# Both halves of the value products in one burst, behind all eight exponentials, with new tables of turns

## The diff under test

On TensorE, the turn ahead of each half and the waits for seven and for eight exponentials are gone; in their place one wait for all eight stands ahead of both halves, so the 16 products of a chain's layer (32 instructions) are emitted as one piece. Two turns a layer and chain are gone on TensorE, whose table is 64 digits shorter. The other engines' pieces are the same. All five tables are new: of each the first and the last line are shown.

```diff
 TURNS = {
     "PE": (
-        "0000100010001001221101010010132003121220002200232130223311013103131312131132210223102231302223132230"
+        "0000100010000011011120021100101001202122301213201122112132130332013223013223033221022132330130231233"
...
-        "103212132302302311303212010313021201200113002113232232233333"
+        "103323100320113213020322102313012331032021231320320311330021123031010100110032113232323233223322"
     "ACT": (
-        "0123000111220000032300000000311100111112111221102230022313212233222303130332211333022233112123033002"
+        "0123000111020020000020000013000113111113001121112202200211222232230331031212233033313332122312203300302"
...
-        "3322333223333333"
+        "2233322233223322"
     "DVE": (
-        "0000100000101012001000011121321211212121321231322302323203323202302303030333331100001110112200022212102"
+        "0000100000001001010001121111212121111123222203232232023232222330000033133133330330101011012200011212120"
...
-        "2323232003110222100013113303001112220011222333330101012223332233333232233333"
+        "3220302021110300331131000111001123232322330010113332223332223332223322332322"
     "POOL": (
...
-        "122111113322222333330001112220003330011111222000002211111333332222233333"
+        "012121113322222333330001112223330000011111222000002211111333333232323322"
     "SP": (
-        "0123012301230123012300112233"
+        "0123012301230123012300113322"

                 wait("v8")
+                wait("exp", TOK_HEADS)
                 for half in range(2):
-
-                    yield
-                    pe.wait_ge(sig["exp"][c], cnt.now("exp") + TOK_HEADS - 1 + half)
                     for t in range(TILES):
                         for j in range(4):
                             last = pe.matmul(by_turns[half][32 * j:32 * j + 32, 0:S], v8[c][:, t, 4 * half + j, :],
                                              pr[c][:, 4 * half + j, t * S:(t + 1) * S], start=(t == 0), stop=(t == 1),
                                              tile_position=(0, 32 * j), skip_group_check=True)
                     last.then_inc(sig["values"][c], 1)
-                cnt("exp", TOK_HEADS)
                 yield
                 wait("oT", 2)
```

More of the change, by code:

```diff
@@ new lines @@
+        "1200330010300213200320113112210113010301210232020201202121021312013110201233213032231032132023213230"
+        "2021321300313020033023030123001332110312110013110010021002223022301232112021101113123120212330212330"
+        "3232123323302012313200313020303203032013001320231130012211300121102020102201230232013021122310132210"
+        "1223103122333133230321031203123033303130312031323032130101302321302101201323123213213010231232010301"
+        "0023020031203013013012130211011121120202132132102210322300021303312303302332131131123203103321201222"
@@ new lines @@
+        "0020133233103203210320113123022310213133120320123213023023101303221010003103202310032100030211003201"
+        "0322331032102023001130022111100131213210233220323223013013311112131022133022132032133221330123021321"
+        "2030130202002100310303121011320101310102110023202301223320211323101313121313012031221332023130223301"
+        "2233123012032323100100203203020113001111212113013020203123200232233011220313102131011203312203120231"
+        "3223130223302331013212032031312002011300210013103101011221023120032221202102212101303102333113032323"
@@ L250 @@
+        "0231230212031322031323301233021023133232021031031032120120120312301232013201320130213201031232302301"
+        "3103100320011201100210022110322110321023021322130130232131233230303200013211013311031230221220210323"
+        "103323100320113213020322102313012331032021231320320311330021123031010100110032113232323233223322"
     ),
     "ACT": (
-        "0123000111220000032300000000311100111112111221102230022313212233222303130332211333022233112123033002"
-        "0000000000313100111131120111220011222221122203203312322310313333333212213300100230023300002000331001"
@@ L254 @@
[L254 to L262, removed]
-        "3322333223333333"
+        "0123000111020020000020013000113111113001121112202200211222232230331031212233033313332122312203300302"
@@ new lines @@
+        "0000130011000131130121123121101022002211222222002213130133233223313313321033200300002000300031110301"
+        "1113111231122023010211222222200122231130332332233133133320213030200000000003301211223311003221012231"
+        "1122211122200001122333333133133233320331101103202322003333112100121120232230300130013300120211121010"
+        "1133210223221220301332331330230213021013023012102003122311003230021321133311202211032330202200033100"
+        "3310002011001121003023012112223311031332221133322211333223322310120023300130020003000001111112130212"
@@ new lines @@
+        "1320231112332031312221333022330123221133022213133120320030020030001000111111111011230122133023230223"
+        "3110222333112220333022310123322331223030020300101101100110001112112023223311223300122233002122333113"
+        "3320032311202213332203210013101010311020001112200012123220311232012332233021333022133333220011003113"
+        "2222333301012010210021123223303013310122000200100113113201132222102201321330333321230103120310210321"
+        "0210032113230200322131100323130022111223332203301331001120001113000111000111001123013210332332223332"
@@ L281 @@
-        "3233102003010203213111121030322223112000032333002320301111011113301020202020010111212012121123333223"
-        "2323232003110222100013113303001112220011222333330101012223332233333232233333"
+        "0000100000001001010001121111212121111123222203232232023222330000033133133330330101011012200011212120"
+        "1022000033101021202102320313010313121212112113123123223232220220223330003003311333003030101131232133"
+        "3000222202110101001002200220101021033111111231321321312312121220203232323023202200033311333033103010"
@@ new lines @@
+        "3101332313233000222201201010101020202020002011133212212111312323223113212101101222222333000303033300"
+        "0303030303003311232333330011211202120200111111133121222332323232211133331223330003120001023000230302"
+        "3030300301110011010111111222122222221121212330301133321130302323020332320000200002011333101003110033"
+        "3301212110111112211231301212222330223222310312223303221333330000231032303312312003213111213100203022"
+        "2001310202033330303002200000111113113122010202021001212121112113300032322003233132123221200033333333"
@@ new lines @@
+        "3000111222111030320322110033322200333212001330100032223311121222113113131122312231310232103132323202"
+        "2023033330000011001111122303002222012301013103130320202021010302313003131111212132113213112123223322"
+        "3320330223232323330001010111110000011212133010202323230320301010102202120030123011301313012112121312"
+        "3132322322332233232222333030331100000111110000022111312321220023330310113010010212102021210303010310"
+        "1201313121222222223232322223333333333333001100010111012200020222113130201013131303011322222220021103"
@@ L283 @@
+        "3331330312232012012323323333000111000000011100111012221112222002202101212333200133303011323213213323"
+        "2222003333100100331130010320120010001111112112200020032123221211231302223130313322303222313303210233"
+        "3103321320000301201113211300223222231133330000223300001111011133120212020000000121211211213133213333"
+        "3220302021110300331131000111001123232322330010113332223332223332223322332322"
     ),
     "POOL": (
-        "0001112002233311022000330001111002212211221132333002233311330022000003311110022221111001222333322333"
@@ L286 @@
[L286 to L289, removed]
-        "122111113322222333330001112220003330011111222000002211111333332222233333"
+        "0001110022211333220000000331111001112222112223333002211333232300000001111330022221112221100223333113"
@@ new lines @@
+        "3300220033000111103302222111222112233003333300003300000112211211222111331122233223333333000001111122"
+        "2223003333000001111111223322222333330001110002220033300000111112222211111333332222233303300011223311"
+        "0022003300011110022221113332213213330022331122330000111100011100223322331122233300223311223300001111"
+        "0001112200223311332223323233001100110022101323002111220013133322222333330001001111222223333300110000"
+        "012121113322222333330001112223330000011111222000002211111333333232323322"
```

## What the kernel has to compute

```python
h = emb[x] + pos                                   # (8, 256, 64)
for l in range(4):
    q, k, v = (einsum('bsd,hdk->bhsk', h, w[l]) for w in (wq, wk, wv))   # 8 heads of 8
    w = softmax(einsum('bhsk,bhtk->bhst', q, k) / sqrt(8), axis=-1)
    att = einsum('bhst,bhtk->bhsk', w, v)
    h = layernorm(h + att @ wo[l] + bo[l], gamma[l], beta[l])
    h = layernorm(h + relu(h @ w1[l] + b1[l]) @ w2[l] + b2[l], gamma[l], beta[l])
```

## The kernel as it stood

| | |
|---|---|
| median of three runs | 910.46 us |
| time of the profiled execution | 910.14 us |
| span of the profile | 908.2 us |
| TensorE busy | 799.7 us (88%) |
| VectorE busy | 663.2 us (73%) |
| ScalarE busy | 538.1 us (59%) |
| GpSimd busy | 209.2 us (23%) |
| share of the last chain: TensorE, VectorE, ScalarE | 57%, 22%, 12% |
| mean granted clock of TensorE | 0.968 |

### Its profile

How to read it: one execution, slowest core, us unless ns; L and a number is a source line. 1 busy time by engine, 2 the same in 40 slices (tenths; PEclk the granted TensorE clock), 3 DMA queues, 4 the chain that set the end, 5 groups by cost and what they waited for, 6 DMA issues and landing times.

```text
span 908.2 us, 19345 instructions
## 1 busy us (share of the span) xinstructions
PE 799.7 (88%) x7208; PEld 573.3 (63%) x7208; DVE 663.2 (73%) x2460; ACT 538.1 (59%) x1206; POOL 209.2 (23%) x533
## 2 busy tenths in 40 slices
PE   1589899989999999899699989898899999989986
PEld 1357566666668886566455666666657888756653
DVE  5696969879676767747779588987868676676573
ACT  2387787868633335534668778786873423654464
POOL 6212223222312211102401222213232121110220
PEclk9999999999999999899899999999999999979969
DMA  6000000000000000000000000000000000000000
GB/s 201 3 1 2 1 1 2 1 1 2 1 2 2 2 1 1 1 2 1 4 4 8 1 2 1 2 1 2 1 2 2 2 2 1 1 1 1 1 1 12
DMA packets 3551, 6.41 MB, mean 7 GB/s; under 512 B 2777, under 2 KB 2921, under 8 KB 3201
## 3 DMA queue, kind: packets, MB, share of 16 engines
q1 hardware_dynamic: 2946, 4.67, 1.7%
q0 software_dynamic: 512, 0.53, 0.3%
HBM read 4.59 MB, written 0.52 MB: 6 GB/s over the span
## 4 chain that ended last, share of the span: by engine, by line
PE 57%; DVE 22%; ACT 12%; issue 4%; POOL 2%; DVEq 0%; ACTq 0%; POOLq 0%
PE both L591 6%; DVE nm L1214 5%; PE both L531 4%; ACT pr L951 4%; PE both L566 4%; PE both L785 4%; PE both L816 3%; PE both L540 3%; PE both L615 3%; PE both L524 3%; PE both L580 3%; PE both L681 2%; PE both L695 2%; ACT rT L939 2%; PE both L846 2%
## 5 line engine op out<-in xcount | busy, mean ns | idle before, releaser
L1214 DVE TENSOR_REDUCE nm<-both 128x2 f32<-128x512 f32 x256 | 168.0, 681 | 22.9 <-PE both L566 22.2
L951 ACT ACTIVATE pr<-both 128x512 f32<-128x512 f32 x256 | 142.5, 610 | 10.6 <-PE both L580 9.3
L566 PE MATMUL both<-rT 128*128 128x256 bf16 x512 | 93.7, 279 | 13.6 <-DVE nm L1214 5.7
L580 PE MATMUL both<-rT 128*128 128x256 bf16 x512 | 91.4, 274 | 10.1 <-ACT pr L951 6.6
L1457 POOL TENSOR_SCALAR var<-mv 128x2 f32<-128x2 f32 x104 | 23.0, 221 | 319.5 <-DVE mv L1126 187.2
L1458 POOL TENSOR_TENSOR rstd<-var,minus_half 128x2 f32<-128x2 f32 x120 | 84.7, 707 | 9.4
L531 PE MATMUL both<-resident,hT 128*128 128x64 f32 (+3 forms) x416 | 76.7, 308 | 6.0 <-ACT hT L917 4.8
L531 PEld LDWEIGHTS both<-resident,hT 128*128 128x128 f32 x416 | 62.8, 204 | 18.4 <-ACT hT L917 7.3
L917 ACT COPY hT<-both 64x256 f32<-64x256 f32 x120 | 44.0, 372 | 48.6 <-PE both L524 47.7
L566 PEld LDWEIGHTS both<-rT 128*128 128x128 bf16 x512 | 41.9, 100 | 47.1 <-DVE nm L1214 20.0
L939 ACT COPY rT<-both 64x1024 bf16<-64x1024 bf16 x64 | 64.3, 1005 | 10.1 <-PE both L540 8.9
(11 more groups left out here) (243 smaller groups left out, 2066.9 us busy)
## 6 DMA issues: line engine op xcount, KB each, us to landing
resident<-packed SPq DMA_DIRECT2D x1, 2728.0 KB
resident<-packed SPq DMA_DIRECT2D x1, 621.6 KB
pr<-packed SPq DMA_DIRECT2D x1, 512.0 KB
out<-s SPq DMA_DIRECT2D x8, 64.0 KB, 1.7
tokens<-table,ids POOLq DMA_INDIRECT x16
rT<-nmT SPq DMA_DIRECT2D x16, 4.0 KB
rT<-nmT SPq DMA_DIRECT2D x8, 1.0 KB
pr<-packed SPq DMA_DIRECT2D x1, 102.0 KB
```

What stands on the lines that cost most here:

```text
L566: last = pe.matmul(by_turns[n % 2][:, t * S:(t + 1) * S], qTa[c][:, n // 2, t * P:(t + 1) * P], kT[c][:, n // 2, n % 2, :], start=True, st ...
L580: last = pe.matmul(by_turns[n % 2][:, t * S:(t + 1) * S], kT[c][:, n // 2, n % 2, t * P:(t + 1) * P], qTb[c][:, n // 2, :], start=True, st ...
L951: eng.activation(pr[c][:, n, :], by_turns[n % 2][:], ACT.Exp, scale=TOK_HD ** -0.5).then_inc(sig["exp"][c], 1)
L1214: dve.tensor_reduce(nm[c][:].rearrange("p (t h) -> p t h", t=TILES)[:, :, n], by_turns[n % 2][:].rearrange("p (t s) -> p t s", t=TILES), X ...
```

## Forecast, written ahead of the run

The prediction took TensorE to bound the kernel in the token layers. From 910.5 us it took 1 for joining, added 0.5 for the later wait and took 3 for the tables: 907 us, range 899 to 916.

## Measured

The kernel now needs 1.7% more time.

The changed kernel takes 924.85 us, the median of four runs (923.82 to 929.02), against 909.97 us for the kernel before (909.11 to 911.93). The ratio is 1.0169, with a 95% interval of 1.0133 to 1.0205: slower by 14.9 us. The profiled execution took 925.4 us, with a span of 923.6 us at a mean granted clock of 0.964; the one before had 908.2 us at 0.968.

What follows compares the result with a forecast made beforehand.

Steps and rivals of the forecast that it cites:

- faster the likeliest: Whole kernel against the one before: faster 0.50, within 0.3% 0.23, slower 0.27.
- the new tables: End of the run: chains 2 and 3 alternate and cover each other's waits, saving 3 us of TensorE's 12.3 us idle.
- the held first half: Token layers, ahead of the products with the values: waiting for the last exponential adds 0.5 us, other chains covering the rest.
- strongest way to the other side: Middle of the layers: engines stall 1 to 2 us behind unready chains, held halves adding; some 915 us; slower had 0.27.
- the 0.7 us of idle time ahead of the products: TensorE's total idle time before the products with the values, cited with three ready chains for counting only 0.5 us.
- an upper bound: Added wait in the token layers: at most 0.61 us in each of 4 layers of 2 passes, 4.9 us on one chain.
- The joined halves: Products with the values on TensorE: joining 32 bursts saves at most 2.6 us, perhaps 1 us.

## Looking back

### Why the prediction was wrong

The prediction was 907 us, within 899 to 916, with faster the likeliest; the kernel took 924.85 us against 909.97. Two steps of its sum failed: it put the new tables at 3 us saved, and the held first half at 0.5 us, because the work of the other chains would cover the wait. Its strongest way to the other side, stalls from the new orders in the middle of the layers, is nearest to what happened, but stopped at 915 us.

**The main cause.** The kernel before was ordered around an early start of these products. The burst takes that start away, and the new tables hide the later wait only by an order whose second pass is longer. With the burst put into the old order and nothing else changed, the kernel took 933.85 us against 910.13, 23.7 us more. The change with its new tables took 14.9 us more, some 9 us less than that. In the changed kernel the loss goes with the order of the second pass: from its first exponential to the end of the run it takes 449.8 us instead of 429.4, 20.4 us more, less 5.0 us that the first pass had gained. With the new order in the second pass alone, the same stretch took 447.0 us, with the new order in the first pass alone 430.5. TensorE idles 49.3 us in it instead of 39.7, and 48.7 and 38.7 us in those two kernels. The other half of the 20.4 us is busy time, 400.5 us instead of 389.7, with 20 products more in the stretch and a granted clock of 0.94 instead of 0.96.

**The new tables: 3 us saved at the end was forecast, from a last chain that no longer ends alone.** This step failed. The end got no better: in the last 78 us TensorE was idle 14.4 us (78 - 63.56) instead of 12.3, at a granted clock of 0.84 instead of 0.89. What the tables do is hide the wait. In the new order, giving the first half its early wait back changed nothing, 924.54 against 924.85 us, and TensorE stood only 2.5 us ahead of the products in the changed kernel. The price is elsewhere. TensorE's wait for the maxima of the first scores rose from 5.7 to 12.1 us in all; in the second token layers it rose from 1.8 to 8.5 us, and was 7.7 us with the new order in the second pass alone and 1.8 with it in the first alone. The exponentials of the second pass ran from 473.8 to 679.4 us, 205.6 us instead of 198.6, and the stages behind the token layers stretched from 202 to 215 us, as the first chain reached them 17.8 us late and more of the work was still to do.

**The held first half: 0.5 us was forecast; in the old order it costs 20.5 us.** This step failed in its reason. With the first half waiting for eight exponentials instead of seven, and no other edit, the kernel took 931.13 us against 910.62. Three readings led astray. The prediction took the 0.7 us of idle time ahead of the products as a sign that a later wait would be covered too. That idle time was small because the wait was early: at one place the products began 0.52 us ahead of the end of the last exponential and hid it. With the later wait TensorE stood 16.2 us ahead of them in all, 16.1 us for the exponential. Next, it counted on the other three chains to fill the gap. In a given order they can't: the order of an engine is fixed by its table, so while one chain waits, the products of the others stand behind it. The Trainium skill, "Trainium Architecture — The Big Picture", section "Inside one NeuronCore", says that each engine has its own instruction stream and that engines are synchronized only through semaphores. The trace agrees, with 0.60 us at one place in which TensorE is idle between two pieces of work while it waits for the exponential.

Last, it gave an upper bound, 0.61 us in each of 4 layers of 2 passes along one chain, 4.9 us. On the bounding engine the gaps of all four chains count, since a gap in front of any chain delays all. But 32 x 0.61 = 19.5 us, an estimate from the exponential's mean duration, comes near the 20.5 us in part by chance: TensorE waited at 22 places, 16.1 us in all, 0.73 us on average and 1.85 us at the longest, where ScalarE had three copies for other chains between the seventh and the eighth exponential. The rest of the 20.5 us is mostly busy time, 4.8 us more (804.5 for 799.7) at a lower granted clock.

In the changed kernel the later wait did cost no more than the forecast 0.5 us, as far as the two medians (924.85 and 924.54 us) tell. That is luck and not the cover that was forecast: the new order hides the wait, and in the old one it cost 20.5 us.

**The joined halves: 1 us saved was forecast.** The products did get shorter, 61.5 us of busy time against 64.4. But with the turns joined and the old waits kept, the old order took 917.07 us against 910.62: 6.5 us slower, not 1 us faster. The likely reason, which no run isolates, is that a turn fewer leaves no place between the halves for the work of another chain.

**The clock.** The time withheld by it, 1 less the mean granted clock times the span, is 4.2 us more (33.2 against 29.1), so it can be at most that much of the 15.4 us between the two spans. The Trainium skill, "TensorE: Matmul & The Clock Gate", section "Terms", prices throttled time at the share of pulses that are held back. Two executions that differ little otherwise are in keeping with that: with the two old waits in the new order, the profiled one had a span of 917.2 us at 0.970, which withholds 27.5 us, 5.7 us less than in the changed kernel, and TensorE was busy 804.2 us, 4.8 us less. So most of the 6.4 us between those two spans can be clock, and the medians of the two kernels are the same. The 4.2 us are a balance: behind the second token layers alone 21.5 us are withheld (215 us at 0.90) instead of 14.1 (202 us at 0.93).

**What stays open.** How the loss in the new order splits between the joined turn and the choice of order wasn't tried, nor was the new order with the two turns of before. In the old order the joined turn alone made the second pass, from its first exponential to the end, 4.3 us longer (482.2 to 915.9 us, 433.7 instead of 429.4), against the 20.4 us of the change. Which turns of the new tables make TensorE wait for the maxima isn't known either. The two kernels with one pass new and one old took 921.92 and 931.21 us, but both lose some of it where the two orders meet, so their totals are no shares of the 14.9 us.

### What to carry to other kernels

In a kernel whose engines run in a fixed order, a small idle time ahead of a wait says that the wait is early enough, not that it could be later; look whether the producer of the later value is still running when the consumer starts. Price a delay on the bounding engine over all the places and all the chains where it occurs, and not along one chain; and take the time from one producer's end to the next one's end in the order of their engine, not the length of one producer. An order tuned around an overlap loses it when the dependence moves, and a new order must be judged by what it gives up elsewhere: test the dependence in the old order first, alone.

### What the runs showed of the hardware that was not expected

The same turns run again take nearly the same time. The kernel with the first pass old and the second new follows the one before in its first pass: its copies behind the token layers start at 239.2 to 281.0 us, 1.8 us later at either end, and these are the rows (of this kernel):

```profile
L972 ACT COPY rT<-both x4: 363/363/364, 239.2 to 281.0; 64x256 f32<-64x256 f32 x4
```

So a difference of one or two microseconds at a milestone says nothing, and one of several can be read from single traces, while the totals of one kernel spread over 5 to 7 us (923.82 to 929.02, and 919.11 to 926.43).

In the second pass of the new order the exponentials took 645 ns each in the median, and 640 ns in the kernel that has it in the second pass alone, where the old order has 598 ns. The instruction and the data are the same. What stretches them was not tried. It is no loss by itself: the records overlap more, and ScalarE's busy time with these 128 exponentials was 69.2 us instead of 71.1.
